# Expert tiles of 256 and 128 rows in place of 256 alone, in a cross-attention and expert-layer kernel

## The edit

The tile list becomes 16 tiles of 256 rows ("pairs" of 128-row units) followed by 8 tiles of 128 rows. The counts are taken in units of 128: each expert gets tiles of 256 for its whole pairs, in order, until 16 are given out (the last expert's take what is left over), and what remains goes to the tiles of 128. The list of the small tiles is made by a second chain of small VectorE operations. A tile of 128 has its hidden rows in 2 groups of 4 chunks in place of 4 groups of 2. Tiles past the end of the list are neither gathered nor are their weights loaded; before, two were. The loops over tiles are partly unrolled where the widths meet and at the end.

```diff
-TILES = TOKENS // TILE + E - 1
+PAIRS = TOKENS // TILE
+SINGLES = E
+TILES = PAIRS + SINGLES
...
         def tiles(eng, body):
-            body(0, 0)
-            with eng.Fori(0, (TILES - 1) // 2) as i:
-                body(2 * i + 1, 1)
-                body(2 * i + 2, 0)
+            body(0, 0, 2)
+            with eng.Fori(0, (PAIRS - 4) // 2) as i:
+                body(2 * i + 1, 1, 2)
+                body(2 * i + 2, 0, 2)
+            for j in range(PAIRS - 3, PAIRS + 2):
+                body(j, j % 2, units_of(j))
+            with eng.Fori(0, (SINGLES - 4) // 2) as i:
+                body(2 * i + PAIRS + 2, 0, 1)
+                body(2 * i + PAIRS + 3, 1, 1)
+            for j in range(TILES - 2, TILES):
+                body(j, j % 2, 1)
+
+        def units_of(j, near=None):
+            if not isinstance(j, int):
+                return near
+            return 2 if j < PAIRS else 1
+
+        def units_before(j, near):
+            if isinstance(j, int):
+                return j + min(j, PAIRS)
+            return 2 * j if near == 2 else j + PAIRS
+
+        def exists(j):
+            return not isinstance(j, int) or j < TILES
...
+        def groups(w):
+            return 4 if w == 2 else 2
+
+        def group(n, w):
+            size = FC // groups(w)
+            return range(size * n, size * n + size)
+
+        def h_out(f, w):
+            size = FC // groups(w)
+            return h_bank(f // size)[:, (f % size) * w * P:(f % size + 1) * w * P]
...
@@ sync @@
-            def tile_body(j, par):
+            def tile_body(j, par, w):
                 if not isinstance(j, int) or j > 0:
-                    load_vec(j + 1, 1 - par)
-                    load_w(j + 2, par)
+                    if isinstance(j, int) and j == PAIRS - 3:
+                        sp.wait_ge(meta_ok, 2)
+                    if exists(j + 1):
+                        load_vec(j + 1, 1 - par, w)
+                    if exists(j + 2):
+                        load_w(j + 2, par)
...
@@ gpsimd @@
-                    out_ids(j - 1)
-                    scatter(j - 1, 0)
-                    scatter(j - 1, 1)
-                first_ids(j + 2, par)
-                gather(j + 2, par, 0)
-                gather(j + 2, par, 1)
+                    was = units_of(j - 1, w)
+                    out_ids(j - 1, was)
+                    for k in range(was):
+                        scatter(j - 1, k, was)
+                if exists(j + 2):
+                    coming = units_of(j + 2, w)
+                    first_ids(j + 2, par, coming)
+                    for k in range(coming):
+                        gather(j + 2, par, k, coming)
...
@@ scalar @@
-            def tile_body(j, par):
-                w1_part(j + 1, 1 - par, 0)
-                for n in range(FC // 2):
-                    hidden(j, par, n)
-                    hidden_hi(j, n)
-                expert_x(j + 1, 1 - par)
+            def tile_body(j, par, w):
+                more = exists(j + 1)
+                if more:
+                    w1_part(j + 1, 1 - par, 0)
+                for n in range(groups(w)):
+                    hidden(j, par, n, w)
+                    hidden_hi(j, n, w)
+                if not more:
+                    return
+                expert_x(j + 1, 1 - par, units_of(j + 1, w))
                 w1_part(j + 1, 1 - par, 1)
-                w2_part(j + 1, 1 - par, 0)
-                w2_part(j + 1, 1 - par, 1)
+                w2_part(j + 1, 1 - par, 0, w)
+                w2_part(j + 1, 1 - par, 1, w)
...
@@ vector @@
+            link(dve.tensor_scalar(step_col[:], pairs, -2.0, float(RANKS), ALU.mult, ALU.add))
+            list_tiles(0, PAIRS, pairs, 2.0)
+            put_meta(0, PAIRS, 2)
+
+            def list_singles():
...
+                list_tiles(PAIRS, SINGLES, singles, 1.0)
...
+                put_meta(PAIRS, SINGLES, 1)
+
+            list_singles()
...
+                    was = units_of(j - 1, w)
+                    store_tile(j - 1, 1 - par, was - 1, was)
                     w2_rest(j, par, 0)
                     w2_rest(j, par, 1)
-                hidden_lo(j, 0)
-                hidden_lo(j, 1)
-                w1_rest(j + 1, 1 - par, 0)
-                hidden_lo(j, 2)
+                more = exists(j + 1)
+                hidden_lo(j, 0, w)
+                if w == 2:
+                    hidden_lo(j, 1, w)
+                if more:
+                    w1_rest(j + 1, 1 - par, 0)
+                hidden_lo(j, groups(w) // 2 if w == 2 else 1, w)
                 residual(j, par, 0)
-                hidden_lo(j, 3)
-                expert_x(j + 1, 1 - par)
-                w1_rest(j + 1, 1 - par, 1)
-                residual(j, par, 1)
-                store_tile(j, par, 0)
+                if w == 2:
+                    hidden_lo(j, 3, w)
+                if more:
+                    expert_x(j + 1, 1 - par, units_of(j + 1, w))
+                    w1_rest(j + 1, 1 - par, 1)
+                if w == 2:
+                    residual(j, par, 1)
+                    store_tile(j, par, 0, w)
...
@@ tensor @@
                 for f in range(FC):
-                    if f % 2 == 0:
+                    n = f // (FC // groups(w))
+                    first, last = f == group(n, w)[0], f == group(n, w)[-1]
+                    if first:
                         if some(FC * (j - 1) + f + 2):
-                            pe.wait_ge(h1_ok, FC * (j - 1) + f + 2)
+                            pe.wait_ge(h1_ok, FC * (j - 1) + group(n, w)[-1] + 1)
                     fs = slice(f * P, (f + 1) * P)
                     for k in range(DC):
-                        ins = three(h_bank(f // 2)[:, (f % 2) * TILE:(f % 2 + 1) * TILE], w1_hi[par][:, k, fs],
-                                    w1_lo[par][:, k, fs], xe_hi[par][:, k], xe_lo[par][:, k], k == 0, k == DC - 1)
-                    if f % 2:
-                        ins.then_inc(mm1_ok, 1)
-                turn_rows(j + 1, 1 - par)
-                for k in range(HALVES):
+                        ins = three(h_out(f, w), w1_hi[par][:, k, fs],
+                                    w1_lo[par][:, k, fs], xe_hi[par][:, k, q], xe_lo[par][:, k, q],
+                                    k == 0, k == DC - 1)
+                    if last:
+                        ins.then_inc(mm1_ok, FC // 2 // groups(w))
+                if exists(j + 1):
+                    turn_rows(j + 1, 1 - par, units_of(j + 1, w))
+                for k in range(w):
```

More of the change, by code:

```diff
@@ L193, in xattn_experts @@
         ids = sb("ids", [P, E * RANKS], I32)
[L194 to L198, removed]
-        ends = sb("ends", [P, E])
[L200 to L204, removed]
+        cnt = sb("cnt", [P, E], I32)
+        units_i = sb("units_i", [P, 2, E], I32)
+        units = sb("units", [P, 2, E])
+        cum = sb("cum", [P, E, E])
+        ends = sb("ends", [P, E])
+        used = sb("used", [P, E])
+        singles = sb("singles", [P, E])
+        step_col = sb("step_col", [P, E])
+        past = sb("past", [P, PAIRS, E - 1])
+        past_t = sb("past_t", [P, PAIRS, E - 1])
+        start_f = sb("start_f", [P, PAIRS])
+        meta_f = sb("meta_f", [P, 2, TILES])
+        meta = sb("meta", [P, 2, TILES], I32)
         def in_parts(buf):
@@ L411, in load_w, with load_vec @@
                                  ).then_inc(w2_in[par], 16)
-            def load_vec(j, par):
-                if some(2 * (j - 1)):
-                    sp.wait_ge(resid_ok, 2 * (j - 1))
+            def load_vec(j, par, near=2):
+                if some(units_before(j - 1, near)):
+                    sp.wait_ge(resid_ok, units_before(j - 1, near))
                     settle(sp, settled)
@@ L445, in _ @@
             for k in range(HALVES):
-                sp.wait_ge(stored[k], 16 * TILES)
+                sp.wait_ge(stored[k], 16 * (TILES, PAIRS)[k])
             for loaded in (w1_in, w2_in):
                 for par in range(2):
-                    last = TILES + 1 - (TILES + 1 - par) % 2
-                    sp.wait_ge(loaded[par], w_value(last, par))
+                    sp.wait_ge(loaded[par], w_value(last_of(par), par))
         @block.gpsimd
@@ L465, in _ @@
             pool.iota(tok_no[:], pattern=[[1, QT]], base=1, channel_multiplier=QT, **kw).then_inc(made, 1)
-            pool.iota(thr[:], pattern=[[0, E], [TILE, MAXT]], base=0, channel_multiplier=0, **kw).then_inc(made, 1)
-            pool.iota(tile_j[:], pattern=[[1, META], [0, E - 1]], base=0, channel_multiplier=0, **kw).then_inc(made, 1)
+            pool.memset(least[:], 0.0).then_inc(made, 1)
+            pool.iota(tile_j[:], pattern=[[1, PAIRS], [0, E - 1]], base=0, channel_multiplier=0, **kw).then_inc(made, 1)
             pool.wait_ge(made, 12)
+            pool.memset(least[:, 0, 0:1], 2.0).then_inc(made, 1)
+            pool.memset(least[:, 1, 0:1], 1.0).then_inc(made, 1)
+            pool.memset(least[:, 1, E - 1:], float(PAIRS)).then_inc(made, 1)
```

(183 more changed lines are left out.)

19 lines of the change are left out of this document (10 added, 9 removed).

## The program it belongs to

```python
x = x + xattn(layernorm(x), ctx, ctx, Wq, bq, Wk, bk, Wv, bv)
assign = argmax(x @ centroids.T, axis=1)             # one expert of 8 per token
xn = layernorm(x) * ln_g[e] + ln_b[e]
h  = relu(xn @ w1[e].T + b1[e])                      # 256 -> 1024
y  = x + h @ w2[e].T + b2[e]                         # 1024 -> 256
a  = sigmoid(x @ centroids.T)[:, e]
out = x + (a * y + (1 - a) * x)                      # of the token's own expert
```

## The kernel as it stood

| | us |
|---|---|
| time, median of 3 runs (lowest to highest) | 742.16 (740.79 to 742.46) |
| the profiled execution's own time | 742.51 |
| its span in the trace | 740.8 |
| TensorE busy (share of the span) | 704.7 (95%) |
| VectorE busy | 617.5 (83%) |
| ScalarE busy | 452.6 (61%) |
| GpSimd busy | 259.8 (35%) |

### Profiler output for the unedited kernel

How to read it: one execution, slowest core, us unless ns; L and a number is a source line. 1 busy time by engine, 2 the same in 40 slices (tenths; PEclk the granted TensorE clock), 3 DMA queues, 4 the chain that set the end, 5 groups by cost and what they waited for, 6 DMA issues and landing times. The chain is left out here.

```text
span 740.8 us, 15549 instructions
## 1 busy us (share of the span) xinstructions
PE 704.7 (95%) x4477; PEld 623.6 (84%) x4477; DVE 617.5 (83%) x1522; ACT 452.6 (61%) x787; POOL 259.8 (35%) x234
## 2 busy tenths in 40 slices
PE   8999999999999999999999827999999999999993
PEld 7888888888888888888888726999999999999992
DVE  6766987996888887879978873999999999999993
ACT  4544536445445445364455415898988889888982
POOL 2321313222323223123232321445454544445452
PEclk9999999999999999999999957999999999999997
DMA  5311113204103103123020137686877768786761
GB/s 192 143 58 58 47 40 120 80 1 143 57 0 142 57 23 122 57 78 119 2 114 1 58 94 264 177 276 191 278 228 243 241 234 248 230 279 189 226 187 56
DMA packets 35747, 99.14 MB, mean 134 GB/s; under 512 B 9595, under 2 KB 15101, under 8 KB 33664
## 3 DMA queue, kind: packets, MB, share of 16 engines
q1 hardware_dynamic: 29504, 86.09, 34.8%
q0 software_dynamic: 6208, 12.67, 5.4%
HBM read 90.83 MB, written 14.48 MB: 142 GB/s over the span
## 5 line engine op out<-in xcount | busy, mean ns | idle before, releaser
L543 POOL DMA_INDIRECT row_sb<-rows,tok x50 | 55.3, 1107 | 128.7 <-DVE xn L1226 68.9
L1302 PE MATMUL ps_pv<-v_hl,pt_hi 128*128 128x512 f32 x256 | 93.3, 398 | 0.7 <-DVE pt_lo L947 0.7
L657 ACT ACTIVATE probs<-ps_s,neg_max 128x1536 f32<-128x1536 f32 x32 | 49.4, 1544 | 67.4 <-DVE neg_max L942 67.4
L484 POOL TENSOR_TENSOR v_hl<-v_raw,v_hl 128x1024 fp32r<-128x1024 f32 x18 | 43.1, 2398 | 123.7 <-ACT v_hl L627 123.7
L1294 PE MATMUL ps_s<-xt_hi,k_hi 128*128 128x256 f32 x276 | 79.3, 287 | 2.3 <-DVE xt_lo L1216 2.3
L1295 PE MATMUL ps_s<-xt_lo,k_hi 128*128 128x256 f32 x276 | 79.2, 287 | 0.0
L1296 PE MATMUL ps_s<-xt_hi,k_lo 128*128 128x256 f32 x276 | 79.1, 287 | 0.0
L1257 DVE TENSOR_TENSOR v_hl<-x_both,v_hl 128x512 fp32r<-128x512 f32 x92 | 63.3, 688 | 17.9 <-ACT v_hl L810 17.9
L801 ACT ACTIVATE x_both<-ps_s,vec 128x256 f32<-128x256 f32 x138 | 57.4, 467 | 31.2 <-PE ps_s L1296 31.2
L665 ACT ACTIVATE pt_hi<-ps_a 128x512 fp32r<-128x512 f32 x63 | 37.5, 595 | 58.1 <-PE ps_a L1378 57.8
L930 DVE TENSOR_REDUCE mx<-ps_s 128x1 f32<-128x512 f32 x96 | 64.4, 684 | 8.7 <-PE ps_s L1296 7.7
(11 more groups left out here) (253 smaller groups left out, 2198.1 us busy)
## 6 DMA issues: line engine op xcount, KB each, us to landing
x<-in_keys_src SPq DMA_DIRECT2D x24, 512.0 KB, 5.0
k_raw<-in_keys_src SPq DMA_DIRECT2D x24, 512.0 KB, 5.0
v_raw<-in_vals_src SPq DMA_DIRECT2D x24, 512.0 KB, 7.0
k_raw<-in_keys_src SPq DMA_DIRECT2D x9, 1024.0 KB, 4.9
v_raw<-in_vals_src SPq DMA_DIRECT2D x9, 1024.0 KB, 4.9
rows<-row_sb SPq DMA_DIRECT2D x7, 1032.0 KB, 4.4
h_sb<-in_vals_src SPq DMA_DIRECT2D x12, 512.0 KB, 6.5
probs<-in_vals_src SPq DMA_DIRECT2D x12, 512.0 KB, 7.5
```

What stands on the lines that cost most here:

```text
L484: pool.tensor_tensor(*args, ALU.subtract).then_inc(ctx_lo_ok, 1)
L543: pool.indirect_dma_start(out=g[par][:, k, :], out_offset=None, in_=rows[:, :], in_offset=bass.IndirectOffsetOnAxis(ap=tok[par][:, k:k + 1 ...
L1302: return pe.matmul(bank[:], ahi, b_hl.rearrange("p n d -> p (n d)"), start=first, stop=last)
```

## A guess before measuring

The prediction took TensorE to bound the expert stage, with VectorE and ScalarE close behind. It summed 742 + 7 (stage) - 2 (end) = 747 us, between 728 and 784; faster 0.42, same 0.06, slower 0.52.

## Measured

Run time went up by 0.77%.

| | before | after |
|---|---|---|
| time, median of 9 runs (lowest to highest), us | 742.16 (740.79 to 743.14) | 747.72 (744.42 to 750.76) |
| the profiled execution's own time, us | 742.51 | 750.5 |
| its span, us | 740.8 | 748.7 |

The ratio is 1.0077, with a 95% interval of 1.006 to 1.0095: slower by 5.6 us. The changed kernel also spreads more, over 6.3 us in place of 2.4, and its profiled execution is one of the long ones; what the trace gives is therefore more than the median's 5.6 us.

What follows compares the result with a forecast made beforehand.

Steps and rivals of the forecast that it cites:

- main step: Expert stage: a tile of half the rows takes 11.1 us against 11.8 us for a full one.
- 7 us more for the stage: Expert stage: 16 large tiles at 189 us plus eight small at 89 us make 278 us, against about 271 before.
- 2 us less at the end: End of the kernel: one scatter and a needless gather go, about 2 us.
- Narrow matmuls save next to nothing: Small tile's first product: 48 matmuls of 128 columns at 0.12 us each, as for 256, 5.8 us.
- The chain after the first product is no longer covered: Small tile: waiting for last hidden rows, turned rows, weight copy and remainder, 4.9 us, outlasts the shortened second product.
- The small tile at 11.1 us: Each small tile: 5.8 us first product, 4.9 us wait, some 0.4 us handing over; 89 us for eight.
- The clock at full level throughout: Expert stage: TensorE's times reckoned at full clock, with no term for a lower clock.
- The large tiles as before: The 16 kept tiles of 256 rows: 11.8 us each, 189 us, unchanged.
- The upward case: Narrow fp32r products need several passes, 0.21 us each: small tile 15.4 us, kernel 781 us; no separate chance given.
- the downward one: Matmuls of 128 columns cost half, 0.06 us; ScalarE paces small tiles at about 9 us: 730 us; no separate chance given.

## Review

### Why the time rose, and where the prediction held

The forecast was 747 us, slower; 747.72 was measured. Its main step held: a tile of half the rows costs nearly what a full one does, so the smaller tiles gain nothing, and this is the main cause of the outcome. That the number came so close is in good part luck. The terms that the forecast counted, 7 us more for the stage and 2 us less at the end, measured 1.9 us more (at full clock) and 3.0 us less, which alone would have left the time about where it was. The rise came from two terms that it put at nothing: the clock, 3.3 us of the median, and the large tiles, 4.1 us in the profiled execution.

- **Narrow matmuls save next to nothing: held.** The prediction took 0.12 us for a matmul of 128 columns, as for 256, and so 5.8 us for the first product of a small tile. Measured: 0.111 us, 5.3 us. A tile of half the rows takes 10.8 us at full clock in place of 11.9, and 8 such tiles take 85.4 us (with the clock kept up by idle matmuls) against 83.4 for the 7 large ones they stand for. With 24 matmuls in that product in place of 48 the kernel took 731.0 us, about the 730 us that the forecast gave for matmuls at half the cost; with the product 256 columns wide again, 749.0 us. Every matmul here loads its own weights. The Trainium skill, page "TensorE: Matmul & The Clock Gate", section "LDWEIGHTS (loading the stationary operand)", puts the nanoseconds of a weight load at its columns divided by 1.2, an estimate of 107 ns for 128. That fits as a floor at full clock, where matmuls of 128 columns start 111 ns apart and those of 256 columns 120. At the lower clock level the same matmuls start 213 ns apart, and a load, which overlaps the others, takes 333 ns in the trace in place of 192; there the measurement decides. That the loads set the pace is inferred: no run changed them alone.
- **The chain after the first product is no longer covered: held.** The prediction summed 5.3 us from the end of the first product to the next tile's start; 5.5 us were measured, with 0.9 us of waiting for w1's low part in it. It overlooked a second wait, 0.9 us in the middle of the second product, for the second of now 2 groups of hidden rows in place of 4; whether more groups would remove it was not tried. Inside the chain that wait costs little: the next tile waits for w1 all the same. With the split of the small tiles' weights cut to a fraction, the wait for w1 went, a tile took 9.8 us and the kernel 739.2 us.
- **The small tile at 11.1 us: 0.3 us too long** at full clock, 2.6 us over eight. The last one, with no next tile to wait for, is shorter still (9.95 us), and a large tile took 11.9 us in place of the 11.8 reckoned. So the 7 us more for the stage (6.2 before rounding) were 1.9 to 2.0 at full clock.
- **The clock at full level throughout: missed.** The forecast gave the clock no term. In the profiled execution two small tiles took 13.3 and 13.5 us, with the granted clock at the lower level for about 10 us each. Three idle matmuls put into each of TensorE's two pauses per small tile kept it at 1.00 and took the kernel to 744.5 us: 3.3 us of the median's rise go with the clock, and 5.3 us of the profiled execution's.
- **The large tiles as before: missed.** Fourteen of them took 167.5 and 169.0 us in the two traces with the old list of 23 tiles, and 170.2 to 174.1 us in the six with the new one. In those TensorE waited 2.0 to 4.9 us for gathered rows (0.4 and 1.2 with the old list), and once 0.6 to 1.6 us ("issue" in the profile) in the second tile behind the end of the loop over large tiles. The full tiles of the new list move more in the gather and scatter queue over these tiles, 10.5 MB against 9.2. With an eighth of the tokens left out of gather and scatter (9.1 MB) the waits for rows were still 2.0 us, so their cause stays open; the other wait was not taken apart.
- **2 us back at the end: 1 us too little.** From the last matmul to the end it is 9.7 us in place of 12.75; the kernel before without the fetches and the work ahead for missing tiles, and nothing else changed, took 741.15 us in place of 743.79, 0.4% less.

The profiled execution adds up: -0.4 up to the third tile, +4.1 in the large tiles, +7.2 in the small ones (1.9 without the clock), -3.0 at the end, 7.9 us. The upward case of the prediction, 0.21 us for a narrow matmul at full clock, did not occur, nor did the downward one of 0.06 us: the trace has 0.111.

### What to carry to other kernels

Before cutting a tile, price each of its parts at the smaller size: here the rows are the moving side of one product, whose 48 weight loads stay, and the weights of the other; only the second halves, and all copies of the weights stay too. What a stage at full load hides behind TensorE comes out when TensorE's part shrinks, as waits and as a lower clock. A bundled change is worth taking apart: leaving out the fetches past the end was a gain of 0.4% by itself, hidden in a loss. A forecast that comes out should be held against the trace term by term, too: here two misses made up for two others.

### What the runs showed of the hardware

- fp32r matmuls of 128 columns, each with its own weights, start 0.111 us apart at full clock and 0.213 us apart at the lower level; with 256 columns it is 0.12 us at full clock. Each weight load takes 0.192 us at full clock and 0.333 at the lower level, overlapping the others.
- The granted clock fell to the lower level in a stretch where TensorE had only short pauses, 0.77 to 0.94 us, two to a tile. It fell in the midst of the narrow matmuls, at 683.42 us, 2.7 us after the last pause. It did not fall with pauses of 0.8 and 1.1 us, two to a tile, where the matmuls were 256 columns wide, nor with the pauses filled. This is one trace of each kernel; the mean granted clocks of the other runs (0.977 to 0.979 with 256 columns, 0.975 to 0.981 with the pauses filled, 0.963 to 0.976 in the changed kernel) agree.
